# Delta layer: pairs of batches in opposite column halves, decay sums before the solve, block stores before the second intra tiles

**Trace summary.** The page is one execution under the profiler, slowest core; times in us unless marked ns, Lnnn a source line. Parts: engine busy times, 40 slices in busy tenths (PEclk is TensorE's granted clock), DMA queues, the critical chain, the costliest instruction groups (busy, mean ns, idle before and its releaser), DMA issues. The chain is left out here.

```text
span 1975.4 us, 29575 instructions
## 1 busy us (share of the span) xinstructions
PE 1821.7 (92%) x9996; PEld 1330.3 (67%) x9996; DVE 1281.8 (65%) x3321; ACT 1005.3 (51%) x2341; POOL 147.1 (7%) x124
## 2 busy tenths in 40 slices
PE   6899999999999999999999754899998899999897
PEld 4678768777876877787687752555555656776654
DVE  5778788788878788888888758322223634454535
ACT  5667776676677667667766431211112244444421
POOL 1011011101101110110111000000000000000000
PEclk8999999999999999999999877899999999999999
DMA  2101110110111011011101100122331000000010
GB/s 88 33 13 29 38 38 7 34 39 16 26 36 40 6 33 40 14 28 38 38 7 22 22 32 0 55 80 79 91 93 59 27 27 27 14 13 13 17 42 29
DMA packets 134866, 68.43 MB, mean 35 GB/s; under 512 B 108720, under 2 KB 117424, under 8 KB 134448
## 3 DMA queue, kind: packets, MB, share of 16 engines
q1 hardware_dynamic: 134704, 66.45, 13.1%
HBM read 59.01 MB, written 7.41 MB: 34 GB/s over the span
## 5 line engine op out<-in xcount | busy, mean ns | idle before, releaser
L436 PE MATMUL ps<-xT,w_in 128*128 128x512 f32 x512 | 227.3, 602 | 13.3 <-DMA w_in<-in_w_in 7.1
L436 PEld LDWEIGHTS ps<-xT,w_in 128*128 128x128 f32 x512 | 97.8, 193 | 133.3 <-issue 124.4
L1379 PE MATMUL ps<-xT,m_w 128*128 128x512 f32 x400 | 181.9, 598 | 0.7 <-PEq L107 0.7
L918 DVE SCALAR_TENSOR_TENSOR conv<-raw,conv_cur,conv 128x1020 f32<-128x1020 f32 (+2 forms) x96 | 121.2, 1276 | 44.0 <-ACT conv L695 41.7
L1416 ACT ACTIVATE m_sg<-ps 128x512 f32<-128x512 f32 x50 | 29.9, 597 | 221.1 <-PE ps L1379 221.1
L1459 DVE TENSOR_TENSOR m_mid<-ps,m_weight 128x512 f32<-128x512 f32 x44 | 30.5, 692 | 165.4 <-PE ps L1379 165.4
L918 DVE SCALAR_TENSOR_TENSOR vT<-raw,conv_cur,vT 128x1020 f32<-128x1020 f32 (+2 forms) x96 | 135.2, 1409 | 2.3
L1379 PEld LDWEIGHTS ps<-xT,m_w 128*128 128x128 f32 x400 | 76.6, 192 | 76.5 <-issue 74.0
L462 PE MATMUL ps<-w_z,xT 128*128 128x256 f32 x512 | 126.2, 379 | 0.0
L590 PE MATMUL ps<-w_out,E 128*128 128x256 f32 x512 | 116.9, 382 | 0.0
L462 PEld LDWEIGHTS ps<-w_z,xT 128*128 128x128 f32 x512 | 96.0, 190 | 19.5 <-issue 7.7
(11 more groups left out here) (291 smaller groups left out, 4005.8 us busy)
## 6 DMA issues: line engine op xcount, KB each, us to landing
m_w<-in_m_w SPq DMA_DIRECT2D x25, 384.0 KB, 3.4
w_in<-in_w_in SPq DMA_DIRECT2D x16, 512.0 KB, 4.6
m_weight<-m_comb_rows SPq DMA_DIRECT2D x20, 256.0 KB, 4.3
x_w<-in_x_w SPq DMA_DIRECT2D x8, 640.0 KB, 3.9
w_z<-in_w_in SPq DMA_DIRECT2D x16, 256.0 KB, 3.1
w_out<-in_w_out SPq DMA_DIRECT2D x16, 256.0 KB, 2.9
d_blocks_out<-blk_uu SPq DMA_DIRECT2D x16, 256.0 KB, 3.0
f_raw<-in_f_w SPq DMA_DIRECT2D x8, 384.0 KB, 3.0
```

The costliest lines, as they stand in the source:

```text
L436: done = pe.matmul(ps[:, 2 * (ct % 2) + h, :], w_in[:, c, ct * P:(ct + 1) * P], k.xT[:, c, h * 512:(h + 1) * 512], start=c == 0, stop=c == ...
L918: ins = dve.scalar_tensor_tensor(to, src, conv_cur[:, w:w + 1], to, ALU.mult, ALU.add)
L1379: done = pe.matmul(ps[:, 4 + 2 * half + m, :], w_gu[q][:, m, c, :], k.xT[:, c, half * HALF:(half + 1) * HALF], start=c == 0, stop=c == KT - 1)
```

**Old kernel.**

| what | before |
|---|---|
| median of three runs | 1983.1 us (1980.85 to 1987.96) |
| the profiled execution: time, span | 1977.17 us, 1975.4 us |
| busy: TensorE, VectorE, ScalarE | 1821.7, 1281.8, 1005.3 us |
| mean granted TensorE clock | 0.953 of full |
| level 0's second product, start in two turns running | 500.19 and 568.75 us |
| four projections in one turn (L436) | 13.97 us from 552.56 |
| VectorE: six tap passes before level 0 (L918) | 7.72 us from 560.65 |
| VectorE: three tap passes after the solve (L918) | 4.75 us from 595.27 |
| ScalarE: silu and squares of the second kind | 568.47 to 571.6 us |
| TensorE: output turning starts (L580) | 609.23 us |

**Reference program.**

```python
decay_mask = jnp.exp(diff * tril) * tril
attn = -(jnp.einsum('bhcid,bhcjd->bhcij', k_beta, key) * decay_mask)
attn = jnp.where(upper, 0.0, attn)
# row by row: attn becomes the inverse of a unit triangular matrix
attn = jax.lax.fori_loop(1, chunk_size, correction_step, attn) + jnp.eye(chunk_size)
value_corrected = jnp.einsum('bhcij,bhcjd->bhcid', attn, v_beta)
k_cumdecay = jnp.einsum('bhcij,bhcjd->bhcid', attn, k_beta * jnp.exp(g)[..., None])
# per chunk
intra = jnp.einsum('bhid,bhjd->bhij', q_i, k_i) * dm_i
v_new = v_i - jnp.einsum('bhid,bhdv->bhiv', kcd_i, last_st)
chunk_out = jnp.exp(g_i)[..., None] * jnp.einsum('bhid,bhdv->bhiv', q_i, last_st) \
          + jnp.einsum('bhij,bhjv->bhiv', intra, v_new)
```

**Modification.** Two batches make a pair. Their level products are issued alternately into the lower and upper 64 PSUM partitions of one bank, first products in the pair's even bank, second products in its odd bank. In level 2 only the 64 rows that count are contracted. In level 0 the pair's two 64-row operands are stacked to one of 128 rows (U_second is block diagonal), so that one matmul of 128 columns replaces two of 64; U_second is loaded by eight transfers instead of four. The fourth projection stands between level 0's two products, the decay sums between level 1 and level 2, the norms between level 2's two. The decay sums go to banks 0 to 3, and ScalarE exponentiates them before the solve. VectorE does the second column tile's taps between level 0's masking and its additions, and writes all of Bm before the second chunk's Im, so that the store of the blocks waits only for Bm.

```diff
-        U_second = sb("U_second", [P // 2, NU, P // 2])
-        Xs = [sb("Xs0", [P // 2, NU, P])] + [sb(f"Xs{s}", [P, NU, P // 2]) for s in OUTER[1:]]
+        U_second = sb("U_second", [P, B // 2, UC, P])
...
         def unit(b, h, c):
-            return b * UC + h * 2 + c
+            return (b % 2 * (B // 2) + b // 2) * UC + h * 2 + c
...
+        def side(b):
+            return slice(b % 2 * (P // 2), (b % 2 + 1) * (P // 2))
+        XS_OF_TURN, XS_BEFORE = 2 + 2 * B, (0, 2, 2 + B)
...
-                sp.wait_ge(bi_ready, t * B + B)
+                sp.wait_ge(bm_ready, t * B + B)
...
                 for r in range(1, BLK, 2):
-                    sp.dma_start(U_second[half(r), :, half(r)], blocks_out[r, :, 0].rearrange("u j i -> j u i"))\
-                        .then_inc(u_loaded, 16)
+                    for w in range(2):
+                        at = slice(w * (P // 2) + half(r).start, w * (P // 2) + half(r).stop)
+                        sp.dma_start(U_second[at, :, :, at].rearrange("p v i n -> p (v i) n"),
+                                     blocks_out[r, w * (NU // 2):(w + 1) * (NU // 2), 0].rearrange("u j i -> j u i"))\
+                            .then_inc(second_loaded, 16)
...
-                pe.wait_ge(raw_done, t * 4 + 3)
+                pe.wait_ge(decay_ready, t * B + 1)
...
+            def sum_decays(t, q):
+                pe.wait_ge(raw_done, t * 4 + 4)
+                pe.wait_ge(cur_ready, t + 1)
+                for b in range(B):
+                    pe.matmul(ps[:, b, :], id_bf, neg_bf.unsqueeze(1).to_broadcast([P, UC, P]), start=True, stop=False)
                     for h in range(GQA):
-                        pe.matmul(ps[:, 4 + b, h * S:(h + 1) * S], pick_cur[q][:, 0, h:h + 1].to_broadcast([PARTS * HV, P]),
+                        pe.matmul(ps[:, b, h * S:(h + 1) * S], pick_cur[q][:, 0, h:h + 1].to_broadcast([PARTS * HV, P]),
                                   rows[:, b * S:(b + 1) * S], start=False, stop=False)
                     for c in range(2):
-                        done = pe.matmul(bank(b).rearrange("p (h c n) -> p h c n", h=GQA, c=2)[:, :, c, :],
+                        done = pe.matmul(ps[:, b, :].rearrange("p (h c n) -> p h c n", h=GQA, c=2)[:, :, c, :],
                                          rows[:, (2 * b + c) * P:(2 * b + c + 1) * P],
                                          pick_cur[q][:, 1, :].unsqueeze(2).to_broadcast([PARTS * HV, GQA, P]), start=False, stop=c == 1)
                     done.then_inc(decay_sum, 1)
...
+            def products(t, q, peeled=False):
+                at = t * B + 1
+                for b in range(B):
+                    if not peeled:
+                        pe.wait_ge(ox_ready, at - B + b)
                     pe.matmul(bank(b), kq[q][:, 2 * b, 0, :], kq[q][:, 2 * b:2 * b + 2, :, :], start=True, stop=True)\
                         .then_inc(kk0_ready, 1)
+                project_z(t, B, peeled=peeled)
                 for b in range(B):
                     project_z(t, (5, 6, 7, 2)[b])
...
+            def times_first(t, n):
+                at_ut = t * (B * (LV - 1)) + (n - 1) * B
                 top, low = slice(0, P // 2), slice(P // 2, P)
                 if n == 0:
                     pe.wait_ge(ut_loaded, t * (8 * BLK) + 8 * BLK)
                 if n < LV - 1:
                     pe.wait_ge(packed, t * (LV - 1) + n + 1)
-                for b in range(B):
+                for pair in range(B // 2):
                     if n == 0:
-                        pe.wait_ge(x_added, t * B + b + 1)
+                        pe.wait_ge(x_added, t * B + 2 * pair + 2)
                     else:
-                        pe.wait_ge(ut_done, at_ut + b)
+                        pe.wait_ge(ut_done, at_ut + 2 * pair + 2)
+                    if n == LV - 1:
+                        pe.sem_inc(x_seen, 1)
                     for i in range(UC):
...
+                        for b in (2 * pair, 2 * pair + 1):
+                            u = unit(b, 0, 0) + i
+                            if n < LV - 1:
+                                done = pe.matmul(half_tile(2 * pair, i)[side(b)], B_second[n][:, u, :], UTs[n][:, u, :],
+                                                 start=True, stop=True)
+                            else:
+                                done = pe.matmul(half_tile(2 * pair, i)[side(b + 1)], Bm[top, u, low], UTs[n][top, u, :],
+                                                 start=True, stop=True)
                     done.then_inc(x_ready, 1)
+            def times_second(t, n):
+                at = t * XS_OF_TURN + XS_BEFORE[n]
+                low = slice(P // 2, P)
                 if n == 0:
-                    pe.wait_ge(u_loaded, t * (24 * BLK) + 24 * BLK)
-                for b in range(B):
-                    pe.wait_ge(xs_ready, at + b)
+                    pe.wait_ge(second_loaded, t * (16 * BLK) + 16 * BLK)
+                for pair in range(B // 2):
+                    pe.wait_ge(xs_ready, at + (pair + 1 if n == 0 else 2 * pair + 2))
+                    if n == LV - 1:
+                        pe.sem_inc(x_seen, 1)
                     for i in range(UC):
-                        u = b * UC + i
                         if n == 0:
-                            done = pe.matmul(half_tile(b, i), Xs[n][:, u, :], U_second[:, u, :], start=True, stop=True)
-                        else:
-                            done = pe.matmul(half_tile(b, i)[top], Xs[n][:, u, :], halves(U[:, u, :], n, 1), start=True, stop=True)
-                    done.then_inc(y_ready, 1)
+                            done = pe.matmul(bank(2 * pair + 1).rearrange("p (w u n) -> p w u n", w=2, u=UC)[:, :, i, :],
+                                             Xs[n][:, pair, i, :], U_second[:, pair, i, :], start=True, stop=True)
+                            continue
+                        for b in (2 * pair, 2 * pair + 1):
+                            u = unit(b, 0, 0) + i
+                            if n < LV - 1:
+                                done = pe.matmul(half_tile(2 * pair + 1, i)[side(b)], Xs[n][:, u, :], halves(U[:, u, :], n, 1),
+                                                 start=True, stop=True)
+                            else:
+                                done = pe.matmul(half_tile(2 * pair + 1, i)[side(b)], Xs[n][low, u, :], U[low, u, low],
+                                                 start=True, stop=True)
+                            if i == UC - 1:
+                                done.then_inc(y_ready, 1)
+                    if n == 0:
+                        done.then_inc(y_ready, 2)
...
                 if more:
                     pe.wait_ge(w_loaded, t * 16 + 32)
-                    for ct in range(4):
+                    for ct in range(3):
                         if ct < 2:
                             pe.wait_ge(v_ready, t * 4 + 2 * ct + 2)
                         project(t + 1, ct)
-                level(t, 0)
-                level(t, 1)
+                times_first(t, 0)
+                if more:
+                    project(t + 1, 3)
+                times_second(t, 0)
+                times_first(t, 1)
+                times_second(t, 1)
+                if more:
+                    sum_decays(t + 1, 1 - q)
+                times_first(t, 2)
                 if more:
                     norms(t + 1)
-                level(t, 2)
+                times_second(t, 2)
                 solve(t, q, more)
...
             def decays(t, q):
...
+                for b in range(B):
+                    act.wait_ge(decay_sum, t * B + b + 1)
+                    act.activation(E[:, b, :, :, :].rearrange("p h c n -> p (h c n)"), ps[:, b, :], ACT.Exp).then_inc(decay_ready, 1)
+            def take_cross(t):
+                for b in range(B):
+                    act.wait_ge(kk0_ready, t * B + b + 1)
+                    act.activation(cross[:, b, :], bank(b)[:, 2 * P:4 * P], ACT.Copy).then_inc(cross_ready, 1)
...
                 extend_u(t)
+                if more:
+                    decays(n, o)
                 solve(t, q)
                 if more:
-                    decays(n, o)
+                    take_cross(n)
                     root_k(n)
...
+                dve.wait_ge(decay_ready, t * B + B)
+                intra = lambda b, c: dve.tensor_tensor(Im[:, b, c, :, :], part(b, 1).unsqueeze(1).to_broadcast([P, GQA, P]),
+                                                       E[:, b, :, c, :], ALU.mult)
                 for c in range(2):
                     for b in range(B):
                         if c == 0:
@@ -949,10 +1001,14 @@
                         else:
                             dve.wait_ge(kk1_ready, at + b)
                         for h in range(GQA):
-                            dve.scalar_tensor_tensor(Bm[:, unit(b, h, c), :], part(b, 0), c_neg[q][:, 2 * b + c, h:h + 1],
```

(156 more changed lines are left out.)

**Effect.** Slower: a run takes 1.8% more time than it did.

The kernel became slower: a median of 2016.2 us (2013.83 to 2018.38) against 1981.97 us for the kernel before on the same chips, ratio 1.0176 with a 95% interval of 1.0135 to 1.0217. The profiled execution has a span of 2014.5 us, 39.1 us more than before.

What follows compares the result with a forecast made beforehand. It took the delta layer's turn as bound by a loop of handoffs, though TensorE is almost never idle. About 1.3 us a turn, 20 us in fifteen turns, plus some 2 us in the last gave 1962 us, range 1938 to 1987.

Steps and rivals of the forecast that it cites:

- Level 0's second products cost 1.8 us instead of 3.78, the opposite halves 1 us instead of 2: TensorE's levels: 16 records of 128 columns replace 32 of 64, saving 2.0 us; five other product groups take 1 us each.
- Level 0 ends about 3 us earlier: Chain from one turn's normalising through projections and levels: level 0 should end about 3 us earlier.
- Then ScalarE takes over, and its copies into U wait for its own earlier work: After level 0: copies into U wait for tap 3 and table load, those for squares starting no earlier than before.
- Levels end 0.5 to 1 us earlier: End of the level stretch, before the solve: expected only 0.5 to 1 us earlier.
- The decay sums, put down at 2.63 us: TensorE's decay sums, 2.63 us from 594.16 to 596.79, move into the level stretch.
- The norms between level 2's products give back 1 us: Level 2: norms now stand between its two products and give back 1 us.
- Nothing but two waits of 0.36 us is saved behind the solve: Behind the solve: VectorE is busy up to its normalising, so removing decay sums saves only two waits of 0.36 us.
- The way to the other side: the second tile's taps behind the masking delay ScalarE: Level 0: VectorE's late taps(1) delay ScalarE beyond level 0's gain; 1 us a turn lost, 1999 us; slower 0.16.

Runs made afterwards that it cites:

- the kernel that ran at full clock: Changed kernel with level 1's three gaps filled, level 2 on all 128 rows and unread matmuls between the norms: 1969.1 us, ratio 0.9949.
- the gaps filled: Changed kernel with unread bf16 matmuls of 256 columns (17, 5 and 4) in TensorE's three waits of level 1: 2004.36 us, ratio 1.0154.

**Why the prediction was wrong.**

**The main cause.** The change made TensorE's work thinner, with more waiting and less done at once, and the chip granted it half clock for about 14% of the delta layer in place of 4% (mean granted clock 0.93 against 0.98 from 130 to 970 us; the share is (1 - clock) / 0.5). With TensorE given unread matmuls in the waits of level 1 and between the norms, and level 2's products back on 128 rows, the changed kernel went from 1.0176 to 0.9949 of the time before (2016.2 and 1969.1 us), and its turn from 71.45 to 68.51 us. Filling only the 2.0 us wait in front of level 1 gave 1.0122, filling two smaller waits as well 1.0154 (the two intervals overlap), the full rows on top of these 0.9983, and the matmuls between the norms the rest. With the waits filled alone the falls came later, into the solve (12.48 us a turn in the mean instead of 10.89), and with the full rows on top some still did (11.63 us).

Point by point, as the prediction put it:

- *Level 0's second products cost 1.8 us instead of 3.78, the opposite halves 1 us instead of 2.* Right in size: 1.95 us and 1.15 us at full clock. The working of the first does not give its figure, though: 2.08 us for 32 records is 0.065 us each and not 0.11; the 16 new records took 0.12 us each. The Trainium skill, "TensorE: Matmul & The Clock Gate", section "Part 3: Packing small matmuls — row/col tiling", describes matmuls at different tile positions running at the same time in one array; the trace agrees for two column halves of 64, with 2.08 us falling to 1.15.
- *Level 0 ends about 3 us earlier.* Right: 32.28 to 29.39 us.
- *Then ScalarE takes over, and its copies into U wait for its own earlier work.* Right. In the kernel before, the first copy waited 0.90 us in the mean of 14 turns, 1.10 us for TensorE in one of them; in the changed kernel it waits in none of the 14 and comes right behind ScalarE's table load. ScalarE's timeline in a turn of the changed kernel that starts at 489.99 us:

```profile
524.24 1.28 ACT L888 ACT_TABLE_LOAD   x1
...
525.84 0.53 ACT L805 ACTIVATE U<-ps 32x128 f32<-32x128 f32 x2
```

The copies begin 0.95 us earlier in a turn (35.20 instead of 36.15 us after its start), of the 2.9 us that level 0 gained.

- *Levels end 0.5 to 1 us earlier.* This step failed. The solve began 1.73 us later in a turn (32.28 + 5.47 + 5.51 = 43.26 before, 29.39 + 6.88 + 8.72 = 44.99 after). Every duration in that sum was one at full clock. The decay sums, put down at 2.63 us, took 4.0 us in one turn (599.76 to 603.76 us), level 1's second products 2.36 instead of 1.15 us, and only a part of that is hidden behind the wait for the transposes: level 2's first products ended 40.85 us into the turns of 69.3 us, and 39.36 us into the matching turns of the kernel that ran at full clock. With the clock at full all through, the solve began after 43.06 us (29.38 + 6.48 + 7.20), or 42.9 without the matmuls between the norms (7.02 us in place of 7.20), 0.2 to 0.4 us earlier than before. So even there the step gave less than its low end. And the kernel before had half clock in level 1 too: it took 4.98 us there in its quickest turns and 5.47 in the mean. Against a kernel before at full clock (32.28 + 4.98 + 5.50 = 42.8 us, an estimate from these rows) nothing is left of the gain.
- *The norms between level 2's products give back 1 us.* Right in direction, too small: at full clock, level 1's end to the solve takes 7.0 us against 5.5, with the decay sums hidden in a wait for the transposes and the norms not.
- *Nothing but two waits of 0.36 us is saved behind the solve.* Right in kind, about half in size: 14.91 to 14.56 us. But the solve itself, not in the sum at all because its work is untouched, went from 10.87 to 11.91 us at the lower clock.
- *The way to the other side: the second tile's taps behind the masking delay ScalarE.* The wrong reason for the right side. With the taps and the fourth projection put back where they were, the kernel took 2012.09 us, a ratio of 1.0172.

**What the profile before had offered.** Busy times of TensorE and granted clock (behind POOL) in the kernel before, in the level stretch of one turn:

```profile
566.00:572.00 6.00, 5.80 (x63) 5.19 (x62) 5.25 (x11) 5.89 (x7) 1.28 (x2) 1.00 0.64 180
572.00:576.00 4.00, 4.00 (x41) 3.93 (x41) 3.76 (x14) 3.43 (x5) 2.12 (x1) 0.60 0.02 6
583.00:594.00 11.00, 11.00 (x89) 10.52 (x87) 7.24 (x26) 7.30 (x30) 0.11 (x1) 1.00 0.00 0
```

The clock already fell there, in level 1, behind small products and with waits under half a microsecond, and recovered before the solve. A change that halves those products and leaves 2 us of waiting beside them works on exactly that spot. The Trainium skill, "TensorE: Matmul & The Clock Gate", section "HAM oscillation — how this bites in real kernels", tells of a loop whose waits bring the clock down anew in each iteration. The changed kernel's trace agrees in that a fall comes back in each of the 14 turns; the waits here are about 2 us and less, and the second fall, in the turns that have two, comes with none.

**What stays open.** The kernel before was at half clock 4% of the time and the filled one not at all, so the 0.5% gained is not the value of the change at equal clock. An estimate from the rows above: a turn before of 69.02 us, less the 0.49 us that level 1 lost to the clock, is 68.5 us, and the changed kernel's at full clock is 68.51 us, or 68.3 without the matmuls between the norms. By this estimate the change itself is worth about 0.2 us a turn or nothing, and the whole loss of 2.43 us a turn is clock. The kernel before was not run with unread matmuls, which would measure this. Neither the full rows nor the matmuls between the norms were tried alone, so the shares of the two in the solve's return (12.48 to 11.63 to 10.89 us) hold only in that order. Why every second turn has a second fall was not tried, nor where the start loses its 7.4 us, of which 5.3 us stay when the delta layer's turns are at full clock.

**What to carry to other kernels.**

Work taken from TensorE in a stretch that waits on other engines is not free to take: look at the granted clock of that stretch first, and cost what follows it at both levels. Where a stretch of small products shows half clock already, a thinner form of it (half the rows, half the time in opposite halves, then a wait) can lose more in the untouched work behind than it saves. Unread matmuls in a wait, and zero rows that are contracted for nothing, are cheap probes: in the waits of level 1 they cost the chain nothing here (6.48 us to the end of level 1, as without them at full clock), between the norms 0.17 us a turn, and they settled the cause.

**What the runs showed of the hardware.**

- TensorE fell to half clock while it was busy without a gap: at 534 us in the changed kernel, behind 1.15 us of 64-row products in both column halves and in the midst of 2.15 us of two-column norms.
- Contracting 128 rows instead of 64 took the same TensorE time (1.37 and 1.36 us for 32 records), and a turn fell from 70.59 to 69.21 us by it.
- Seven bf16 matmuls of 256 columns between eight float32 norms of two columns added 0.17 us (2.05 against 1.88 from the norms' start to the next product), far less than their own time (17 of them in a row take 2.02 us, so seven about 0.8).
- The falls seen differ in length: 6.8 us in the changed kernel (523.9 to 530.7 us and 534.1 to 541.0 us), 3.4 us in one turn with the gaps filled (523.7 to 527.1 us).
